# Attention score products in one half of the array's rows each, and the order of one step's products

## The edit

Heads go by pair `pr` and place `sub` in the pair. Before, the two heads of a pair shared a key stack of 96 rows (three terms of 2 x 16), and a query stack per head held zeros in the other head's rows. Now head `sub` has its three terms in 48 rows from row 64 * `sub`, with the row of maxima behind them, and the query stack has two columns of heads in place of four. The maxima's transpose goes back in two transfers, the loads of a turn are twelve in place of nine, and the memsets change. The four heads' maxima units are listed by pair and place. The fourth `s_unit` of a step is issued ahead of `pv`.

```diff
-    UNITS = [(*u, h) for i in range(len(wide) // 2) for h in range(4) for u in (wide[i], wide[-1 - i])]
+    UNITS = [(*u, 2 * pr + sub) for i in range(len(wide) // 2) for pr in range(2) for sub in range(2)
+             for u in (wide[i], wide[-1 - i])]
+    HALF = P // 2
+    TERMS = 3 * HD
...
-        q_stack = [sb(f"q_stack{i}", [P, 4, seq], F32R) for i in range(SLOTS)]
+        q_stack = [sb(f"q_stack{i}", [P, 2, seq], F32R) for i in range(SLOTS)]
...
-                for quad, kd, qd in ((0, qk_high, qk_high), (1, qk_low, qk_high), (2, qk_high, qk_low)):
-                    at = 32 * quad
-                    sp.dma_start(k_stack[slot][at:at + 32, :, :].bitcast(F32),
-                                 rows(kd, D).rearrange("(pr r) n -> r pr n", r=32)).then_inc(qk_in[slot], 16)
+                for term, (kd, qd) in enumerate(((qk_high, qk_high), (qk_low, qk_high), (qk_high, qk_low))):
                     for sub in range(2):
-                        sp.dma_start(q_stack[slot][at + 16 * sub:at + 16 * sub + 16, sub:4:2, :].bitcast(F32),
-                                     rows(qd, 0).rearrange("(pr s r) n -> s r pr n", s=2, r=16)[sub]
-                                     ).then_inc(qk_in[slot], 16)
+                        at = HALF * sub + HD * term
+                        for stack, d, base in ((k_stack, kd, D), (q_stack, qd, 0)):
+                            sp.dma_start(stack[slot][at:at + HD, :, :].bitcast(F32),
+                                         rows(d, base).rearrange("(pr s r) n -> s r pr n", s=2, r=HD)[sub]
+                                         ).then_inc(qk_in[slot], 16)
...
-                nc.tensor.matmul(s_ps[:, bank, 0:n], q_stack[slot][0:96, h, qb * P:(qb + 1) * P],
-                                 k_stack[slot][0:96, h // 2, c * CHUNK:c * CHUNK + n],
+                rows = slice(HALF * (h % 2), HALF * (h % 2) + TERMS)
+                nc.tensor.matmul(s_ps[:, (u + 1) % 3, 0:n], q_stack[slot][rows, h // 2, qb * P:(qb + 1) * P],
+                                 k_stack[slot][rows, h // 2, c * CHUNK:c * CHUNK + n],
...
-                for h in range(2):
-                    last = nc.tensor.matmul(st[:, u % 2, h, lo:CHUNK], k_stack[slot][0:97, pr, kb * P:(kb + 1) * P],
-                                            q_stack[slot][0:97, 2 * pr + h, c * CHUNK + lo:(c + 1) * CHUNK],
+                for sub in range(2):
+                    rows = slice(HALF * sub, HALF * sub + TERMS + 1)
+                    last = nc.tensor.matmul(st[:, u % 2, sub, lo:CHUNK], k_stack[slot][rows, pr, kb * P:(kb + 1) * P],
+                                            q_stack[slot][rows, pr, c * CHUNK + lo:(c + 1) * CHUNK],
...
                         s_unit(*todo[2])
+                        s_unit(*todo[3])
                         pv(par, g, turn)
-                        s_unit(*todo[3])
...
             for i in range(2):
-                nc.vector.memset(q_stack[i][:, :, :].bitcast(F32), 0.0).then_inc(set_up[i], 1)
-                nc.vector.memset(k_stack[i][96:97, :, :].bitcast(F32), 1.0).then_inc(set_up[i], 1)
+                nc.vector.memset(k_stack[i][32:HALF, :, :].bitcast(F32), 1.0).then_inc(set_up[i], 1)
+                nc.vector.memset(k_stack[i][HALF + 32:P, :, :].bitcast(F32), 1.0).then_inc(set_up[i], 1)
```

More of the change, by code:

```diff
@@ L869, in stage_attention @@
         unused = sb("unused", [P, 3, CHUNK], mybir.dt.bfloat16)
-        top = sb("top", [P, 2, 4, NB], F32)
-        top2 = sb("top2", [P, 2, 4, NB // 2], F32)
+        top = sb("top", [P, 2, 2, 2, NB], F32)
+        top2 = sb("top2", [P, 2, 2, 2, NB // 2], F32)
         top_t = sb("top_t", [4 * NB, P], F32R)
@@ L913, in tops @@
                 sp.wait_ge(max_done, turn * (NU + 1) + NU + 1)
-                sp.dma_start(q_stack[slot][96:97, :, :].rearrange("o h (b q) -> o (h b) q", q=P).bitcast(F32),
-                             top_t[:, :].bitcast(F32)).then_inc(top_in[slot], 16)
+                for sub in range(2):
+                    at = HALF * sub + TERMS
+                    sp.dma_start(q_stack[slot][at:at + 1, :, :].rearrange("o r (b q) -> o (r b) q", q=P).bitcast(F32),
+                                 top_t[2 * NB * sub:2 * NB * (sub + 1), :].bitcast(F32)).then_inc(top_in[slot], 16)
             for slot in range(2):
@@ L930, in _ @@
                 loads = (TURNS + 2 - slot + SLOTS - 1) // SLOTS
-                sp.wait_ge(qk_in[slot], 144 * loads)
+                sp.wait_ge(qk_in[slot], 192 * loads)
                 sp.wait_ge(v_in[slot], 16 * loads)
-                sp.wait_ge(top_in[slot], 16 * ((TURNS + 1 - slot + SLOTS - 1) // SLOTS))
+                sp.wait_ge(top_in[slot], 32 * ((TURNS + 1 - slot + SLOTS - 1) // SLOTS))
         @block.gpsimd
@@ L943, in _ @@
             for i in range(2, SLOTS):
-                nc.gpsimd.memset(q_stack[i][:, :, :].bitcast(F32), 0.0).then_inc(set_up[i], 1)
+                nc.gpsimd.memset(k_stack[i][32:HALF, :, :].bitcast(F32), 1.0).then_inc(set_up[i], 1)
                 pool.wait_ge(set_up[i], 1)
-                nc.gpsimd.memset(k_stack[i][96:97, :, :].bitcast(F32), 1.0).then_inc(set_up[i], 1)
+                nc.gpsimd.memset(k_stack[i][HALF + 32:P, :, :].bitcast(F32), 1.0).then_inc(set_up[i], 1)
                 pool.wait_ge(set_up[i], 2)
@@ L962, in s_unit @@
                 qb, c, h = UNITS[u]
-                n = CHUNK if qb // 4 > c else max(2, qb % 4 + 1) * P
-                bank = (u + 1) % 3
                 if u >= 3:
@@ L969, in s_unit @@
                     pe.wait_ge(max_done, turn * (NU + 1))
-                nc.tensor.matmul(s_ps[:, bank, 0:n], q_stack[slot][0:96, h, qb * P:(qb + 1) * P],
-                                 k_stack[slot][0:96, h // 2, c * CHUNK:c * CHUNK + n],
+                n = CHUNK if qb // 4 > c else max(2, qb % 4 + 1) * P
+                rows = slice(HALF * (h % 2), HALF * (h % 2) + TERMS)
+                nc.tensor.matmul(s_ps[:, (u + 1) % 3, 0:n], q_stack[slot][rows, h // 2, qb * P:(qb + 1) * P],
+                                 k_stack[slot][rows, h // 2, c * CHUNK:c * CHUNK + n],
                                  start=True, stop=True).then_inc(s_ready, 1)
@@ L976, in top_unit @@
                 nc.tensor.transpose(s_ps[0:4 * NB, 0, 0:P],
-                                    top[:, slot % 2, :, :].rearrange("p h b -> p (h b)"),
+                                    top[:, slot % 2, :, :, :].rearrange("p s r b -> p (s r b)"),
                                     ident[:, :]).then_inc(s_ready, 1)
@@ L1008, in _ @@
             pe.sem_inc(o_ready, O_READY0)
-            pe.wait_ge(qk_in[0], 144)
+            pe.wait_ge(qk_in[0], 192)
             for u in range(NU):
@@ L1012, in _ @@
             top_unit(0, 0)
-            pe.wait_ge(qk_in[1], 144)
+            pe.wait_ge(qk_in[1], 192)
             for u in range(PER * EARLY):
                 s_unit(1, u, 1)
-            pe.wait_ge(top_in[0], 16)
+            pe.wait_ge(top_in[0], 32)
             for g in range(AHEAD):
@@ L1031, in _ @@
                         if first:
-                            pe.wait_ge(qk_in[two], (lap + (par + 2) // SLOTS) * 144 + 144)
+                            pe.wait_ge(qk_in[two], (lap + (par + 2) // SLOTS) * 192 + 192)
                         ahead = (par, g + AHEAD, turn) if g + AHEAD < NG else (one, g + AHEAD - NG, turn + 1)
                         if g + AHEAD == NG:
-                            pe.wait_ge(top_in[one], (lap + (par + 1) // SLOTS) * 16 + 16)
+                            pe.wait_ge(top_in[one], (lap + (par + 1) // SLOTS) * 32 + 32)
                         if not first:
@@ L1088, in maxima @@
                     n = CHUNK if qb // 4 > c else (qb % 4 + 1) * P
-                    acc = top[:, par, h, qb:qb + 1] if c == 0 else top2[:, par, h, qb - 4:qb - 3]
+                    acc = top[:, par, h % 2, h // 2, qb:qb + 1] if c == 0 else top2[:, par, h % 2, h // 2, qb - 4:qb - 3]
                     if qb // 4 > c:
@@ L1098, in negate @@
                 dve.wait_ge(max_done, turn * (NU + 1) + NU)
-                nc.vector.tensor_tensor(top[:, par, :, NB // 2:], top[:, par, :, NB // 2:], top2[:, par, :, :],
+                nc.vector.tensor_tensor(top[:, par, :, :, NB // 2:], top[:, par, :, :, NB // 2:], top2[:, par, :, :, :],
                                         ALU.max).then_inc(combined, 1)
@@ L1117, in _ @@
                     maxima((par + 1) % 2, turn + 1, range(PER * EARLY, NU))
-                    negate((par + 1) % 2, turn + 1, (top_in[par], lap * 16 + 16))
+                    negate((par + 1) % 2, turn + 1, (top_in[par], lap * 32 + 32))
                     maxima(par % 2, turn + 2, range(PER * EARLY))
```

## The computation

```python
q = (x @ wq).reshape(b, s, H, hd)          # b = 4, s = 1024, H = 16, hd = 16
k = (x @ wk).reshape(b, s, H, hd)
v = (x @ wv).reshape(b, s, H, hd)
scores = jnp.einsum('bqhd,bkhd->bhqk', q, k) / np.sqrt(hd).astype(np.float32)
scores = jnp.where(causal, scores, jnp.finfo(scores.dtype).min)
attn = jax.nn.softmax(scores, axis=-1)
o = jnp.einsum('bhqk,bkhd->bqhd', attn, v).reshape(b, s, d)
```

## Baseline

| | |
|---|---|
| median of 3 runs | 3664.54 us (3664.5 to 3667.01) |
| the profiled execution | 3665.61 us, its span 3663.8 us |
| busy in the span | TensorE 3411.0 us (93%), ScalarE 1727.4, VectorE 1381.3, GpSimd 322.4 |
| mean granted TensorE clock | 0.966 of full speed |
| first and last `s_unit` product (L970) | 2697.8 and 3257.7 us |
| first and last `st_unit` product (L987) | 2732.6 and 3256.9 us |
| L970 matmul: instructions, median of one | 836, 393 ns |
| L987 matmul: instructions, median of one | 776, 389 ns |

### Its profile

One profiled execution on the slowest core, in us unless ns is written; L12 is line 12 of the kernel. 1 busy time (PEld: TensorE's weight loads), 2 busy tenths in 40 slices (PEclk: granted clock), 3 DMA queues, 4 the chain that ended last, 5 costly groups with the idle time before them and its releaser, 6 DMA issues. The chain is left out here.

```text
span 3663.8 us, 54251 instructions
## 1 busy us (share of the span) xinstructions
PE 3411.0 (93%) x19977; PEld 2049.4 (56%) x19977; DVE 1381.3 (38%) x3243; ACT 1727.4 (47%) x2456; POOL 322.4 (9%) x410
## 2 busy tenths in 40 slices
PE   5999999999999999999999999378979999988997
PEld 3555555555555555555555555257845555557886
DVE  3222221222221122222122221425468778776565
ACT  3454444454444454445444544225526556554433
POOL 0010000000100000100000100150011111112211
PEclk9999999999999999999999999688969999999998
DMA  7000000100000100000100000494344334432212
GB/s 264 12 29 12 18 18 12 41 30 24 29 18 12 41 29 24 24 18 18 35 18 29 24 18 1 135 329 133 104 90 71 61 58 70 71 102 80 69 59 79
DMA packets 141117, 211.47 MB, mean 58 GB/s; under 512 B 12736, under 2 KB 105824, under 8 KB 139872
## 3 DMA queue, kind: packets, MB, share of 16 engines
q1 hardware_dynamic: 132576, 183.17, 18.2%
q0 software_dynamic: 8320, 25.17, 2.1%
HBM read 130.42 MB, written 77.59 MB: 57 GB/s over the span
## 5 line engine op out<-in xcount | busy, mean ns | idle before, releaser
L585 ACT ACTIVATE probs<-f_ps 128x1024 f32<-128x1024 f32 x1024 | 979.3, 1025 | 1103.0 <-PE f_ps L462 1103.0
L474 PE MATMUL acc<-probs,nat 128*64 128x512 f32 x4096 | 963.3, 602 | 0.0
L474 PEld LDWEIGHTS acc<-probs,nat 128*64 128x64 f32 x4096 | 259.8, 136 | 497.9 <-issue 386.6
L462 PE MATMUL f_ps<-uv_high 64*128 64x512 f32 x2048 | 443.5, 429 | 0.0
L1058 ACT ACTIVATE att_probs<-att_st 128x1024 f32<-128x1024 f32 (+3 forms) x388 | 297.5, 812 | 268.6 <-PE att_st L987 268.3
L462 PE MATMUL f_ps<-uv_low,uv_high 64*128 64x512 f32 x2048 | 403.7, 390 | 0.0
L462 PE MATMUL f_ps<-uv_high,uv_low 64*128 64x512 f32 x2048 | 401.4, 388 | 0.0
L970 PE MATMUL att_s<-att_k_stack,att_q_stack 96*128 96x512 f32 x836 | 300.6, 409 | 42.1 <-DMA att_q_stack<-qk_low 21.5
L1093 DVE CUSTOM_DVE_ANT_0 att_unused<-att_s,att_mask 128x128 bf16<-128x128 f32 (+3 forms) x554 | 254.8, 485 | 92.7 <-PE att_s L970 88.9
L637 DVE TENSOR_TENSOR total<-misc,total 128x512 f32<-128x512 f32 x128 | 88.6, 692 | 516.4 <-PE misc L490 516.4
L616 DVE TENSOR_SCALAR proj<-misc 128x512 f32<-128x512 f32 x128 | 88.6, 692 | 486.8 <-PE misc L502 486.8
(11 more groups left out here) (233 smaller groups left out, 4367.2 us busy)
## 6 DMA issues: line engine op xcount, KB each, us to landing
w<-packed_factors SPq DMA_DIRECT2D x64, 512.0 KB, 3.8
sorted_rows<-zeros SPq DMA_DIRECT2D x72, 128.0 KB, 2.1
moe_rows<-sorted_rows SPq DMA_DIRECT2D x72, 128.0 KB, 2.0
sorted_out<-moe_res SPq DMA_DIRECT2D x72, 128.0 KB, 1.7
att_k_stack<-qk_high SPq DMA_DIRECT2D x36, 256.0 KB, 6.7
att_q_stack<-qk_high SPq DMA_DIRECT2D x72, 128.0 KB, 5.8
att_v_win<-v_aug SPq DMA_DIRECT2D x18, 512.0 KB, 9.4
packed_factors<-factor_records SPq DMA_DIRECT2D x8, 1024.0 KB, 8.9
```

Of the source, the lines that this page charges most:

```text
L462: last = nc.tensor.matmul(f_ps[:, RUN_OF[s][1], h, :], mine[part, kind, part_rows], other[part, 1 - kind, cols], start=(n == 0), stop=(n = ...
L474: last = nc.tensor.matmul(acc[h * R:(h + 1) * R, :], nat[par][:, kind, blk, h * R:(h + 1) * R], probs[:, n % 2, i, h, :], start=(blk == 0) ...
L585: nc.scalar.activation(probs[:, n % 2, i, :, :], f_ps[:, i, :, :], ACT.Sigmoid).then_inc(probs_ready, 1)
```

## A guess before measuring

The prediction took TensorE as attention's bound: 71 us saved by the pairs, some 13 us taken back by waits for VectorE, one or two saved in memsets, about 60 us less in sum: 3605 us, between 3588 and 3628.

## Timing with the edit

New time over old: 1.032, so slower.

| | before | after |
|---|---|---|
| median, lowest to highest | 3665.78 us (3664.50 to 3667.28) | 3780.35 us (3760.09 to 3810.86) |
| ratio, 95% interval | | 1.032 (1.0263 to 1.0377): slower |
| profiled execution, its span | 3665.61, 3663.8 us | 3760.09, 3758.4 us |
| mean granted TensorE clock | 0.966 | 0.924 |
| from the first to the last of the 17 transposes of maxima | 523.6 us | 616.1 us |

The last row is the attention loop: one transpose ends each turn's maxima. In the profiled execution, the fastest of the four, it took 92.5 us more, and the whole span 94.6 us more, so the loss lies in the loop. The spread of the runs grew as well, from 3 us to 51 us; the other three had mean clocks of 0.902 to 0.922.

The account below looks back on a forecast made before the run.

Parts of the forecast that it names:

- The pairs in two halves: In attention, two products feeding the exponential cost what one cost: 4.4 us less a turn, 71 us in 16 turns.
- The fourth maxima product ahead of the value product: In attention's light steps it waits for one of VectorE's three buffers, taking back some 13 us.
- The strongest way to the other side: Fourth maxima product delays the value product 0.4 us in each attention step: 77 us, ending near 3671; slower had chance 0.02.
- VectorE as the next bound: In attention, VectorE needs about 25.4 us a turn against TensorE's about 26.6 after the change.
- The set-up: Before attention, the set-up loses one or two microseconds of memsets.

## Review

### Why the prediction was wrong

**The main cause of the 115 us.** TensorE's clock stayed at 1.2 GHz for long stretches of the attention loop. In the profiled execution five whole turns took 43.5 to 44.6 us, where a turn at full clock takes 30.35, and the mean granted clock fell from 0.966 to 0.924. All engines stop between two laps of four turns, for 6.2 to 6.9 us before and up to 9.6 after, and the clock falls there in either kernel; before, it was back within about 20 us, and after one of the stops of the changed kernel it took about 200. The prediction took every duration at full clock and had no term for what the change does to the clock. That is the step that failed first, and it alone turned the sign: the 0.34 us that a turn gained at full clock would have made some 5 us less in 16 turns (an estimate).

**What keeps the clock down: products that use few rows.** With only the order changed and 96 and 97 rows kept, the clock behaved as before (0.964) and the kernel took 3675.4 us. The changed kernel has the same order with 48 and 49 rows, had clocks of 0.902 to 0.924 and took 3780.4 us. With only the half-row products, in the old order, the clock was down for 27, 68 and 31 us about the three stops (0.934 to 0.950, 3690.3 us; one turn in mid-lap took 39.65 us, of which some 34 at half clock, where full clock gives 28.58). With both heads' products on the same half, so that none ran together, it never came back (0.862, 4027.3 us), at a busy share of 39.9 in 40 us. With the maxima products on 112 rows, 64 of which hold no term of their head, it came back within 31 us of each stop (0.956), in the same order and with more changes between kinds of product than the changed kernel has. In the changed kernel the three returns from half clock in the loop lay in the steps with the widest value products, 512 columns on 128 rows.

One run doesn't fit rows alone. With the transposed products on 113 rows, one after the other, and the maxima products left on 48, more rows are used than in the changed kernel, yet the mean clock was lower (0.873), and the clock fell even in mid-lap, with TensorE busy for 4.00 of 4 us. Pauses at its six changes a step, or the lost partners of the transposed products, may add to it; that stays open. A busy column near 100% is no proof of a full clock.

By the Trainium skill, TensorE: Matmul & The Clock Gate, "The HAM clock gate", the default state is the throttled one and activity releases it. The traces agree in that the clock falls at a stop and returns with work. They differ where one reads "activity" as a busy engine: 39.9 us busy of 40 did not release it here, with products on 48 and 49 rows.

**Why both parts together cost much more than their sum** (9.5 and 24.5 us alone, 114.6 together). At half clock the changed kernel is slower for the same products: from a turn's transpose of maxima to the tenth value product behind it 33.3 us went by (2807.81 to 2841.15), and 30.8 with the order undone (3024.02 to 3054.77). So the order spreads the products thinner, and the clock returned later. These times and the clocks are measured; that the thinner spread is what delays the return is the likely reading and was not isolated.

**The pairs in two halves.** Said: two products for the time of one, 4.4 us a turn, 71 us in all. The mechanism exists: with the half-row products and the old order a turn fell from 30.69 to 28.58 us at full clock. But that is 2.1 us, not 4.4; what takes the rest was not measured, and waits for VectorE and the changes between half-row products and the value product are the candidates. In the changed kernel the turn was only 0.34 us shorter than before, and 1.0 us shorter than with the new order on 96 and 97 rows (30.35 against 31.41).

**The fourth maxima product ahead of the value product.** Said: it waits for its buffer in light steps, and takes back some 13 us. The wait was seen rightly and mis-sized, and its place misjudged: it isn't only light steps. The first maxima product (0.53 us), its reduction (0.75), the fourth product (0.31) and the value product now follow each other in a ring; a step is 1.59 us plus the value product, 1.94 to 2.59 us in the steps of one turn, and what the pairs save lies mostly beside it. With the half-row products the order costs 1.8 us a turn (30.38 against 28.58), 29 us in 16 turns at full clock, and 0.7 us a turn even with the old 96-row products, there with hardly a wait in the trace. Dealing the last two maxima products into different halves left the turn at 30.39 us, as a ring through VectorE would.

**The strongest way to the other side.** Said: the same wait, 0.4 us in each step, ending near 3671 us. It named the right wait: 1.8 us a turn at full clock are 0.15 us a step. Yet the clock was missing in it too, and the chance of 0.02 for slower was far too small.

**VectorE as the next bound.** Said: 25.4 us a turn by its busy time. Never reached: with the half-row products and the old order a turn took 28.58 us. In the changed kernel it is the path through VectorE and back that sets the length of a step, and not VectorE's sum.

**The set-up.** Said: one or two microseconds less of memsets. It didn't show: the first transpose of maxima starts at 2723.15 us before and 2723.09 after.

### What to carry to other kernels

When products are packed into part of the array's rows, read the PEclk column about every stall and see whether the new stream brings the clock back; here half the clock in five turns cost some 70 us, and the half rows alone gave 2.1 us a turn, 34 us in all sixteen. A product issued ahead of a long one should not depend on a buffer filled in its own step: then the long one joins a ring through the other engine, and whatever is saved beside that ring is lost. Two parts of a change that cost 9.5 and 24.5 us alone cost 115 together, so time each alone, several times: the spread of the runs, 51 us here against 3, can itself be a sign of the clock.

### What the runs showed of the hardware

- TensorE at half clock with a busy share of 39.9 in 40 us, for 16 turns and some 870 us, where the score products used 48 and 49 rows one after the other.
- A busy TensorE can lose its clock: with transposed products on 113 rows and maxima products on 48 it fell at 2803 us with 4.00 of 4 us busy and no stop, and so at four later places.
- Rows of zeros seem to count: with maxima products on 112 rows, 64 of which hold no term of their head (zeros in the query stack, but for at most one row), the clock came back within 31 us of each stop. One kernel shows it.
- A change between products of 48 and of 113 rows costs about 0.30 us at 1.2 GHz (0.73 us from the start of a 512-column product to the next one, 0.43 of it columns). With maxima products on 112 rows and transposed ones on 49 a turn, with six changes a step in place of two, took 34.6 us at full clock against 30.4. The Trainium skill, TensorEngine Tiling (Array Packing), "Key Properties", says that changing the tiling mode, not just the tile, drains TensorE; the 0.30 us at each change agree with that.
